# A four-layer convolution chain on one core: the third layer begins on three corner tiles, and setup and group change are reordered

## The chip, the cores and the metric

The kernel runs on one core of one Trainium2 chip. The metric is the device time of one execution in microseconds (us). Three timed runs of the kernel before gave a median of 4181.64 us (4180.39 to 4184.05).

## The reference, cut to what matters

The input x has 8 images of 32 channels with 128 x 128 pixels. Four layers follow each other, each with a normalisation over every image and channel (`_gn`) in front and its input added behind:

```python
def _gn(v, G=32, eps=1e-05):          # G = channels: mean and variance over one whole image plane
    ...
    return ((g - m) / jnp.sqrt(s + eps)).reshape(v.shape)

x = x + _L0_conv_ref(_gn(x), ...)     # 3x3 per channel, weights = sigmoid(mean of x @ w1.T + b1)
x = x + _L1_conv_ref(_gn(x), ...)     # 18 offsets by a 3x3 conv, clipped to +-1, deformable 3x3 conv
x = x + _L2_conv_ref(_gn(x), ...)     # Haar DWT, 3x3 depthwise, 1x1, 3x3 conv on 128 channels, gelu, inverse DWT
x = x + _L3_conv_ref(_gn(x), ...)     # 3x3 conv of signs with binarised weights, PReLU, 1x1 skip
```

A layer's normalisation needs the mean and the variance of whole image planes, so no layer can begin before the layer ahead of it is done for that image group.

## The kernel before, in words

The 8 images are worked in NG = 2 groups of GB = 4 images; 4 x 32 channels fill the 128 partitions, and X, the group's four image planes, stays in SBUF through all four layers. Each engine runs a program of its own, written by hand in the order in which it is to run; semaphores join them. The groups are a loop on each engine (`Fori(0, NG)`); inside it the layers follow each other. All other working tiles share one area of SBUF, `arena`, whose parts are cut anew for each stage (`cut[0] = 0`), so two stages that lie over each other cannot overlap in time.

**Setup.** ACT's queue loads the weights, SP's queue loads three of four parts of the first group's X (2 MB each) and the small vectors. Seven weight blocks are then turned by TensorE: DVE spreads a block into the one tile `S` (L1314), PE transposes it into PSUM banks 0 to 2 (L1036), ACT copies it out (L855). DVE waits for PE before it fills `S` again and PE waits for ACT before it writes the banks again. While PE transposes, DVE takes statistics of the X parts (L1288). Then come products of weights (L1041 to L1071), with a last copy on ACT (L864). After it SP loads the fourth part of X (L500) and the row stacks of the first layer (L547), because `ring0`, which holds these stacks, lies over the setup's tiles. DVE takes the statistics of the fourth part, `statistics` aggregates (L1385), PE forms the mean products (L1086, L1090), ACT the sigmoid (L881), and the first layer begins (L1108).

**First layer.** 16 tiles of 8 rows; each needs a stack of shifted rows by DMA (L547). The stack of tile i from the fourth on waits for the conv of tile i - 3.

**Second layer.** 16 tiles with 24 steps each; nothing in it is touched by the change.

**Third layer.** First the normalised X is taken apart into four "corners" (the four pixels of each 2 x 2 square). Eight corner tiles of 16 rows (NS = 8) are made in two buffers `cs`: ACT makes two corners of a tile (L970, L972), DVE two (L1380), SP stores the tile in DRAM with four DMAs (L645). A tile waits until the store of the tile two ahead of it has landed. When all eight have landed, SP loads for each image and each of N2 = 4 row tiles a 18-row piece `ct` (L655), POOL makes four combinations of it in V1 (L464 to L469), PE does the first convolution (L1234 with conv1T), ACT and DVE read it out (L983, L1598 to L1604), and DVE makes the inputs V2 of the second convolution from it (L464 to L469, called on DVE). The second convolution (L1234 with conv2T) follows for the same image. `cs` lies over V2.

**Fourth layer.** 8 tiles of 16 rows, in halves. ACT takes signs (L1009), SP stacks them (L666, four DMAs per tile), PE convolves (L1273, L1277), ACT and DVE finish (L1016, L1017, L1657, L1660), SP stores each half (L673). The result tile `ost` has two buffers: DVE waits until the store of the half two ahead has landed. After tiles 1, 3 and 5 SP loads a quarter of the next group's X over the rows that are done (L500), and after certain halves DVE takes its statistics. `load_rows(i // 2, ds(1 - g, 1))` does the same in the last group, where nothing uses it. The fourth quarter is loaded at the head of the next turn of the group loop.

## Time and profile before

| what | value |
|---|---|
| median of three timed runs | 4181.64 us |
| profiled execution | 4180.09 us, of which span 4178.2 us |
| busy share of the span | PE 85%, DVE 76%, POOL 52%, ACT 17% |
| first matmul of the first layer, group one | 102.89 us |
| first matmul of the third layer, group one and two | 1548.20 us and 3604.19 us |
| fourth layer, first and last half read out by DVE, group one | 2022.40 us and 2125.36 us |
| the same, group two | 4073.55 us and 4172.27 us |

Rows of the trace are read as: start in us, duration in us, engine, line of the kernel, operation, output <- input with partitions x elements, number of instructions, and in brackets how long the engine sat idle ahead of it and what ended that idle time. An engine's busy share over the span is a mean over stages with different limits; what counts for a change is which wait ends last at the place that it touches.

### The profile page before, as it was taken

What the parts mean: (1) busy time and instruction counts of PE and PEld (TensorE: products, weight loads), DVE (VectorE), ACT (ScalarE), POOL (GpSimd) and SP (SyncE); (2) the same over time, 40 slices, a digit from 0 to 9 for tenths busy, and PEclk for the clock granted to TensorE, in tenths of its full rate; (3) what the DMA queues carried; (4) which work ended last, traced back from release to release, by engine and by line L of the source; (5) the groups of instructions that cost most, each with busy time, mean ns of one, the idle gap of its engine ahead of it and who ended that gap; (6) DMA issues with size and microseconds to landing.
All of it is one profiled execution on the core that took longest, in us unless ns stands there. A gap on an engine that the chain in (4) does not pass through costs nothing. (4 is left out here: it accounts for less than half of the span.)

```text
span 4178.2 us, 76672 instructions
## 1 busy us (share of the span) xinstructions
PE 3558.6 (85%) x24952; PEld 1103.2 (26%) x24952; DVE 3176.8 (76%) x3195; ACT 728.8 (17%) x788; POOL 2187.6 (52%) x1158
## 2 busy tenths in 40 slices
PE   3865799999999959996767649999999999599948
PEld 2222122222222214442223212222222222244413
DVE  5768688888888857776356868888888888477665
ACT  1366000000000021111323730000000000321114
POOL 3373677777778732220005627777878777322100
PEclk9887899999999979998879869999999999799969
DMA  5877999999999940000777969999999998310027
GB/s 151 212 286 273 285 314 310 315 311 315 315 316 311 315 165 24 25 22 0 206 198 208 339 231 311 323 307 313 315 311 318 314 314 271 124 29 23 0 47 233
DMA packets 293722, 940.07 MB, mean 225 GB/s; under 512 B 47240, under 2 KB 80080, under 8 KB 292176
## 3 DMA queue, kind: packets, MB, share of 16 engines
q1 hardware_dynamic: 292720, 937.67, 70.3%
q8 instruction: 89, 1.46, 0.1%
q10 hardware_dynamic: 864, 0.54, 0.1%
q14 instruction: 49, 0.40, 0.0%
HBM read 749.21 MB, written 153.41 MB: 216 GB/s over the span
## 5 line engine op out<-in xcount | busy, mean ns | idle before, releaser
L1558 DVE SCALAR_TENSOR_TENSOR arena<-ps,arena 128x1024 f32<-128x1024 f32 x1536 | 1791.2, 1218 | 282.8 <-PE ps L1165 220.0
L802 POOL TENSOR_TENSOR arena<-arena 128x1024 f32<-128x1024 f32 x768 | 1664.8, 2187 | 570.8 <-PE ps L1191 324.3
L1191 PE MATMUL ps<-arena,wq 128*32 128x512 f32 (+1 forms) x10752 | 1317.0, 600 | 0.0
L1165 PE MATMUL ps<-arena,sel 108*128 108x512 bf16 (+1 forms) x3072 | 839.8, 384 | 55.7 <-DMA arena<-product_splits 34.5
L1165 PEld LDWEIGHTS ps<-arena,sel 108*128 108x128 bf16 (+1 forms) x3072 | 205.4, 97 | 956.5 <-DVE arena L1558 569.4
L1234 PE MATMUL ps<-arena,conv1T 128*128 128x512 f32 x768 | 352.2, 621 | 121.6 <-POOL arena L469 100.3
L1191 PEld LDWEIGHTS ps<-arena,wq 128*32 128x32 f32 (+1 forms) x10752 | 272.4, 109 | 673.3 <-issue 619.6
L959 ACT ACTIVATE arena<-ps 128x512 f32<-128x512 f32 x128 | 76.5, 597 | 2069.7 <-PE ps L1191 2069.7
L1234 PE MATMUL ps<-arena,conv2T 128*128 x768 | 353.0, 620 | 29.2 <-DVE arena L1599 29.2
L464 POOL TENSOR_TENSOR arena<-arena 128x576 f32<-128x576 f32 x32 | 47.8, 1495 | 507.6 <-DVE arena L464 498.0
L1632 DVE TENSOR_TENSOR X<-ps,X 32x512 f32 x256 | 273.4, 1068 | 10.4 <-PE ps L1257 6.4
L768 POOL TENSOR_TENSOR X<-arena 128x1024 f32<-128x1024 f32 x32 | 77.5, 2422 | 352.2 <-DVE arena L1470 352.2
L1234 PEld LDWEIGHTS ps<-arena,conv1T 128*128 128x128 f32 x768 | 152.8, 200 | 320.2 <-issue 293.9
L1124 PE MATMUL ps<-arena,woffT 32*32 32x512 f32 x4608 | 185.2, 681 | 34.6 <-ACT arena L900 25.2
L1234 PEld LDWEIGHTS ps<-arena,conv2T 128*128 128x128 f32 x768 | 152.3, 199 | 227.4 <-issue 227.4
L1108 PE MATMUL ps<-arena,w0S 96*32 96x512 f32 x1536 | 185.9, 641 | 22.5 <-issue 20.3
L1288 DVE BATCH_NORM_STATS2 bnst<-X 128x6 f32<-128x512 f32 (+1 forms) x280 | 182.7, 683 | 26.1 <-DMA X<-in_x_dram 21.8
L1135 PE MATMUL ps<-arena,swap 128*128 128x512 bf16 x192 | 73.9, 545 | 124.7 <-DVE arena L1493 124.6
L1273 PE MATMUL ps<-arena,w3S 96*32 96x512 bf16 x2304 | 143.1, 394 | 41.5 <-DMA arena<-arena 30.4
L1657 DVE SCALAR_TENSOR_TENSOR arena<-arena,vec 128x1024 f32<-128x1024 f32 x32 | 41.1, 1284 | 146.9 <-ACT arena L1017 113.7
L1598 DVE TENSOR_TENSOR arena<-arena,ps 128x512 f32<-128x512 f32 x64 | 43.7, 683 | 129.5 <-PE ps L1234 121.3
L784 POOL TENSOR_TENSOR arena<-arena 128x1188 f32<-128x1188 f32 x32 | 87.3, 2727 | 102.9 <-DMA padded_images<-arena 91.0
(179 smaller groups left out, 2458.4 us busy)
## 6 DMA issues: line engine op xcount, KB each, us to landing
arena<-offset_halves SPq DMA_DIRECT2D x768, 512.0 KB, 7.2
arena<-padded_images SPq DMA_DIRECT2D x1024, 164.8 KB, 5.5
padded_images<-arena SPq DMA_DIRECT2D x128, 528.0 KB, 5.4
arena<-padded_images SPq DMA_DIRECT2D x128, 494.2 KB, 6.3
arena<-in_x_dram SPq DMA_DIRECT2D x88, 384.0 KB, 8.9
arena<-arena SPq DMA_DIRECT2D x64, 438.4 KB, 7.8
offset_splits<-arena SPq DMA_DIRECT2D x32, 768.0 KB, 4.0
X<-in_x_dram SPq DMA_DIRECT2D x11, 2048.0 KB, 10.9
```

Of the source, the lines that this page charges most:

```text
L768: po.tensor_tensor(X[:, PADR + i * R0:PADR + (i + 1) * R0, :], y[u], r[u], ALU.add).then_inc(x0_done, 1)
L784: po.tensor_tensor(E[u], flat[:, at + LW:at + LW + EROWS * LW], flat[:, at:at + EROWS * LW], ALU.subtract).then_inc(diff_step, 1)
L802: po.tensor_tensor(A[x % NA], cf[t % NCF], window(1 + kind, b, tap), ALU.mult)\
L1108: last = nc.tensor.matmul(rows(banks(2 * (i % 4) + h)[C * b:C * b + C]), w0S[0:3 * C, b, ky, :], stk0[i % NSTK][0:3 * C, b, at:at + R1, :] ...
L1124: last = nc.tensor.matmul(rows(banks(b)[C * j:C * j + C]), woffT[lo:lo + C, t, :], xq[x][lo:lo + C, a:a + 4, 1 + t % 3:1 + t % 3 + W], sta ...
L1165: last = nc.tensor.matmul(banks(2 * (n % RING) + h), sel[0:k_rows, tap, b % GP, :], st[kind][e][0:k_rows, PX1 * h:PX1 * h + PX1], start=Tr ...
L1191: last = nc.tensor.matmul(rows(banks(6 + b % 2))[C * q:C * q + C], weights, source, start=of_unit < 2, stop=of_unit >= NITEMS // GB - 2)
L1234: last = nc.tensor.matmul(banks(k).rearrange("p (h t) -> p h t", t=T2), weights[:, y, k, :], source[:, k, ds(y, R2) if conv == 0 else ds(R ...
L1273: nc.tensor.matmul(rows(banks(2 * h + n)[C * b:C * b + C]), w3S[0:3 * C, term, ky, :], sgnk[i % NSGN][b][0:3 * C, at + ky:at + ky + 4, 0:W ...
L1288: nc.vector.bn_stats(bnst[:, ds(c, 1), :].rearrange("p a b -> p (a b)"), X[:, ds(c * 4 + PADR, 4), :].rearrange("p h w -> p (h w)")).then_ ...
L1558: stt(out=A[x % NA], in0=rows(banks(2 * (n % RING), 2)), scalar=0.0, in1=window(1 + kind, b, tap), op0=ALU.max, op1=ALU.mult).then_inc(dve ...
L1632: last = nc.vector.tensor_tensor(dst, banks(4 + 2 * u + par)[C * k:C * k + C, :].rearrange("p (h t) -> p h t", t=T2), dst, ALU.add)
```

## The change

**Setup.** X is loaded in eight parts of 16 rows (XPARTS = 8, 1 MB each), all of them at the start. DVE takes the statistics of parts 0 to 5 ahead of its wait for the weights, those of parts 6 and 7 behind the third and fourth weight block. The tile `S` and the PSUM banks of the transposes exist twice, so block n may be filled while block n - 1 is transposed. The statistics' end and the mean products stand ahead of the products for the third layer. `ring0` moves to the end of `arena`, clear of the weight tiles that are still needed, and the first row stacks wait only for the seventh transpose (`blocks_turned`).

**Third layer.** `cs` moves behind the layer's other tiles. SP stores three corner tiles, waits for them, loads the first piece, stores two more, loads the second piece, and so on. ACT and DVE make five corner tiles ahead of the first convolution, two behind its first tile and one behind its second. POOL no longer waits for the stores.

**Group change.** The group loop is written out on every engine. In the fourth layer of group one, SP loads a 1 MB part after each of the first seven tiles and the eighth behind the last store; DVE takes statistics after halves 4, 6, 8, 10, 12, 14 and 15. In the last group there are no such loads and statistics.

```diff
+        RING0 = GB * (NSTK * R0 + 2) * W
+        S = [take(TAPS, P) for _ in range(2)]
-        XPARTS = 4
+        XPARTS = 8
-        STATS_AFTER = (6, 7, 10, 11, 13, 14)
+        STATS_AFTER = (4, 6, 8, 10, 12, 14, 15)
+        CORNERS_FOR = [min(2 * n + 3, NS) for n in range(N2)]
+        CORNERS_BY = [min(2 * n + 5, NS) for n in range(N2)]
...
-            for k in range(XPARTS - 1):
+            for k in range(XPARTS):
                 load_rows(k, slice(0, 1))
...
-                sy.wait_ge(o_ready, 2 + N0 * g)
-                load_rows(XPARTS - 1, ds(g, 1))
+            for g in range(NG):
+                if g:
+                    load_rows(XPARTS - 1, slice(g, g + 1))
                 for i in range(N0):
                     if i == 0:
-                        sy.wait_ge(setup_act, 4)
+                        sy.wait_ge(blocks_turned, NTURN)
...
+                stored = 0
+                for n in range(N2):
+                    for i in range(stored, CORNERS_FOR[n]):
+                        store_corners(i)
+                    stored = CORNERS_FOR[n]
                     for u in range(2):
-                        i = 2 * j + u
...
-                    hold(sy, cor_stored[u], COR0 * (1 + NS // 2 * (g + 1)))
+                        hold(sy, cor_stored[u], COR0 * (1 + NS // 2 * g + (stored + 1 - u) // 2))
+                    load_corners(0, n // 2, n % 2)
...
-                    if i % 2 and i // 2 < XPARTS - 1:
-                        load_rows(i // 2, ds(1 - g, 1))
+                    if g + 1 < NG and i < XPARTS - 1:
+                        load_rows(i, slice(g + 1, g + 2))
...
-                for u in range(2):
-                    hold(po, cor_stored[u], COR0 * (1 + NS // 2 * (g + 1)))
...
+            def means(g):
+                pe.wait_ge(l0_step, L0_STEPS * g + 1)
...
+            means(0)
             nc.tensor.transpose(ps[:, 0:P], nat_pw, ident[:, :]).then_inc(blocks_turned, 1)
...
+            for n in range(XPARTS - 2):
+                ve.wait_ge(x_loaded[n], 16)
+                for c in range(4 * n, 4 * n + 4):
+                    image_stats(c)
             ve.wait_ge(w_turned_loaded, W_TURNED)
...
             for n, (used, view, dst) in enumerate(turned):
-                if n:
-                    ve.wait_ge(blocks_turned, n)
+                if n > 1:
+                    ve.wait_ge(blocks_turned, n - 1)
...
+            moments(0)
             ve.wait_ge(blocks_copied, NTURN + 2)
...
+                made = 0
+                for n in range(N2):
+                    for i in range(made, CORNERS_BY[n]):
+                        make_corners(i)
+                    made = CORNERS_BY[n]
+                    if n == 0:
+                        hold(ve, edges_ready, 3 * g + 2)
+                    first_conv(g * GB, n, n % 2)
```

`store_corners`, `load_corners`, `make_corners`, `first_conv` and `moments` hold the lines that stood in the loops before. What it does to the order on SP at the head of the third layer (corners: the DRAM copy of the corner tiles; arena: the SBUF tiles `cs` and `ct`). Before, one turn of the store loop and the head of the load loop:

```order
L645 DMA corners<-arena 128x528
L638 REGISTER_ALU
L638 COMPARE_AND_BRANCH
L491 ISA
L650 UNCONDITIONAL_BRANCH
L650 ISA
L655 ISA
L655 DMA arena<-corners 32x1188
```

Now:

```order
L653 DMA corners<-arena 128x528 x12
L660 DMA arena<-corners 32x1188 x4
L653 DMA corners<-arena 128x528 x8
L660 DMA arena<-corners 32x1188 x4
L653 DMA corners<-arena 128x528 x8
L660 DMA arena<-corners 32x1188 x4
L653 DMA corners<-arena 128x528 x4
L660 DMA arena<-corners 32x1188 x4
```

Four DMAs are one tile: three tiles are stored ahead of the first load, then two, two and one. On DVE the corner operations (L1380 before, L1443 now) stood in a loop of their own ahead of the convolution. Now they stand in the first image's convolution (`ps` is PSUM; the last four rows of each convolution tile make V2):

```order
L1443 TENSOR_SCALAR arena<-X,mv,rstd 128x8x32 x20
L1638 TENSOR_TENSOR arena<-arena,ps 128x512
L1639 TENSOR_TENSOR arena<-arena,ps 128x512
L1642 TENSOR_TENSOR arena<-arena,ps 128x16x32
L1644 TENSOR_TENSOR arena<-arena,ps 128x16x32
L469 TENSOR_TENSOR arena<-arena 128x512
L472 TENSOR_TENSOR arena<-arena 128x512
L473 TENSOR_TENSOR arena<-arena 128x512
L474 TENSOR_TENSOR arena<-arena 128x512
L1443 TENSOR_SCALAR arena<-X,mv,rstd 128x8x32 x8
L1638 TENSOR_TENSOR arena<-arena,ps 128x512
```

Four corner operations are one tile, so five tiles stand ahead of the first read-out and tiles 5 and 6 behind its V2. On PE, in the setup, before (L1058: the transpose for the third layer's 1x1 weights; L1086 and L1090: the mean products, in the group loop):

```order
L1054 MATMUL ps<-arena 96x288 x3
L1058 MATMUL ps<-ident,arena 128x128
L1062 MATMUL ps<-ident,arena 128x128 x9
L1064 MATMUL ps<-vec,arena 128x1
L1071 MATMUL ps<-arena,idwt 128x512 x3
L1083 UNCONDITIONAL_BRANCH
```

Now:

```order
L1081 MATMUL ps<-arena 96x288 x3
L1088 MATMUL ps<-mb,rep 96x4
L1092 MATMUL ps<-avg,w1T 128x1 x9
L1097 MATMUL ps<-ident,arena 128x128
L1101 MATMUL ps<-ident,arena 128x128 x9
L1103 MATMUL ps<-vec,arena 128x1
L1110 MATMUL ps<-arena,idwt 128x512 x3
```

The mean products stand ahead of the third layer's weight products, and the jump into the group loop is gone.

## Rows read from the trace of the kernel before

**Rows 1.** Timeline of the setup, 0 to 130 us; columns as told above.

```profile
28.04 0.39 DVE L1293 TENSOR_SCALAR arena<-arena 128x288 f32<-128x288 f32 x1 [28.04 <-DMA arena<-in_L_conv_skip_w_dram]
...
60.16 0.15 DVE L1324 TENSOR_SCALAR vec<-vec 128x1 f32<-128x1 f32 x1
...
66.84 0.47 PE L1058 MATMUL ps<-ident,arena 128*128 128x128 f32 x1
...
82.12 1.45 ACT L864 ACTIVATE conv1T<-ps 128x1536 f32<-128x1536 f32 x1 [10.93 <-PE ps L1071]
...
85.25 4.84 DVE L1288 BATCH_NORM_STATS2 bnst<-X 128x6 f32<-128x512 f32 x8 [8.41 <-DMA X<-in_x_dram]
...
93.11 3.98 PE L1090 MATMUL ps<-avg,w1T 128*128 128x1 f32 x18
...
102.89 24.29 PE L1108 MATMUL ps<-arena,w0S 96*32 96x512 f32 x192 [0.99 <-DVE w0S L1455]
```

**Rows 2.** Groups by line, DVE, 32 to 61 us: busy us, mean ns, idle before.

```profile
L1288 DVE BATCH_NORM_STATS2 bnst<-X 128x6 f32<-128x512 f32 x24 | 14.8, 681 | 0.2
L1314 DVE COPY arena<-arena 32x288 f32<-32x288 f32 (+1 forms) x20 | 9.2, 458 | 0.2
L1314 DVE CAST arena<-arena 32x288 f32<-32x288 bf16 x8 | 3.6, 454 | 0.1
```

**Rows 3.** Timeline at the head of the third layer, group two, 3535 to 3660 us.

```profile
3567.50 1.76 DVE L1380 TENSOR_SCALAR arena<-X,mv,rstd 128x256 f32 x4 [5.24 <-DMA corners<-arena]
...
3575.53 1.76 DVE L1380 TENSOR_SCALAR arena<-X,mv,rstd 128x256 f32 x4 [3.52 <-DMA corners<-arena]
...
3594.35 63.03 SPq L655 DMA_DIRECT2D arena<-corners  x32
...
3599.39 1.16 POOL L464 TENSOR_TENSOR arena<-arena 128x576 f32<-128x576 f32 x1 [4.85 <-DMA arena<-corners]
...
3604.19 43.14 PE L1234 MATMUL ps<-arena,conv1T 128*128 128x512 f32 x96 [50.26 <-POOL arena L469]
...
3617.34 0.69 DVE L464 TENSOR_TENSOR arena<-arena 128x512 f32 x1 [0.18 <-DVE arena L1604]
...
3647.17 13.04 PE L1234 MATMUL ps<-arena,conv2T 128*128 x30
```

**Rows 4.** Busy time by stretch: PEclk is the granted share of 2.4 GHz.

```profile
3604.00:3607.00 3.00, 2.81 (x4) 1.27 (x5) 0.00 (x0) 0.00 (x0) 3.00 (x4) 0.50 0.59 165
```

**Rows 5.** Timeline of DVE in the fourth layer, group one.

```profile
2022.40 1.29 DVE L1657 SCALAR_TENSOR_TENSOR arena<-arena,vec 128x1024 f32<-128x1024 f32 x1 [25.58 <-ACT arena L1017]
...
2047.30 1.29 DVE L1657 SCALAR_TENSOR_TENSOR arena<-arena,vec 128x1024 f32<-128x1024 f32 x1 [3.73 <-ACT arena L1017]
...
2125.36 1.28 DVE L1657 SCALAR_TENSOR_TENSOR arena<-arena,vec 128x1024 f32<-128x1024 f32 x1 [1.13 <-ACT arena L1017]
```

**Rows 6.** Timeline of PE in the fourth layer, group one.

```profile
2086.71 2.13 PE L1273 MATMUL ps<-arena,w3S 96*32 96x512 bf16 x36
...
2094.41 4.03 PE L1273 MATMUL ps<-arena,w3S 96*32 96x512 bf16 x36 [4.51 <-DVE arena L1660]
...
2100.37 3.07 PE L1273 MATMUL ps<-arena,w3S 96*32 96x512 bf16 x36
```

**Rows 7.** Timeline of SP's queue and DVE at the group change.

```profile
2128.20 0.33 SPq L673 DMA_DIRECT2D out_dram<-arena  x1
2132.65 0.36 SPq L500 DMA_DIRECT2D X<-in_x_dram  x1
...
2141.34 4.84 DVE L1288 BATCH_NORM_STATS2 bnst<-X 128x6 f32<-128x512 f32 x8 [13.38 <-DMA X<-in_x_dram]
```

**Rows 8.** Timeline of DVE in the fourth layer, group two.

```profile
4073.55 1.28 DVE L1657 SCALAR_TENSOR_TENSOR arena<-arena,vec 128x1024 f32<-128x1024 f32 x1 [25.94 <-ACT arena L1017]
...
4172.27 1.28 DVE L1657 SCALAR_TENSOR_TENSOR arena<-arena,vec 128x1024 f32<-128x1024 f32 x1 [1.13 <-ACT arena L1017]
```

**Rows 9.** DMA issues, 1990 to 2170 us: KB each, median us to landing.

```profile
arena<-arena SPq DMA_DIRECT2D x32, 438.4 KB, 7.7
```

More of the change, by code:

```diff
@@ L166, in build @@
         nat_w1 = take(TAPS, C)
-        nat_def = take(C, TAPS)
-        nat_w3 = take(C * TAPS)
         nat_skip = take(C)
@@ L198, in build @@
         r = [take(R0, W) for _ in range(2)]
+        GAP0 = cut[0]
+        cut[0] = ARENA - RING0
+        ring0 = take(GB, NSTK * R0 + 2, W)
+        stk0 = [ring0[:, :, R0 * n:R0 * n + R0 + 2, :] for n in range(NSTK)]
         cut[0] = 0
@@ L759, in _ @@
             po.sem_inc(v1_ready, 2)
-            with po.Fori(0, NG) as g:
+            for g in range(NG):
                 for i in range(N0):
@@ L809, in _ @@
                 last.then_inc(edges_ready, 1)
-                for u in range(2):
-                    hold(po, cor_stored[u], COR0 * (1 + NS // 2 * (g + 1)))
                 po.memset(V2[:, :, 0:1, :], 0.0)
@@ L875, in _ @@
             ac.sem_inc(acc_ready, 2)
-            with ac.Fori(0, NG) as g:
-                deviation(LAYERS * g)
+            for g in range(NG):
+                if g:
+                    deviation(LAYERS * g)
                 ac.wait_ge(norm_ready, LAYERS * g + 1)
@@ L1000, in _ @@
                                   .then_inc(gel_ready, 1)
+                made = 0
[3 more added lines that the diff above has]
+                    made = CORNERS_BY[n]
+                    first_bank(0, g * GB, n, n % 2)
+                second_conv(g * GB)
+                with ac.Fori(1, GB) as b:
+                    bq = g * GB + b
+                    with ac.Fori(0, N2 // 2) as j:
+                        for u in range(2):
+                            first_bank(0, bq, 2 * j + u, u)
+                    second_conv(bq)
                 deviation(LAYERS * g + 3)
@@ L1057, in _ @@
             last.then_inc(perms_turned, 1)
+            def means(g):
+                pe.wait_ge(l0_step, L0_STEPS * g + 1)
+                nc.tensor.matmul(banks(7)[0:3 * C, 0:GB], rep3[:, :], mb[:, :], start=True, stop=True)\
+                  .then_inc(padm_ready, 1)
+                pe.wait_ge(avg_ready, g + 1)
+                for t in range(TAPS):
+                    last = nc.tensor.matmul(ps[:, 6 * BANK + t:6 * BANK + t + 1], w1T[:, t, :], avg[:, :],
+                                            start=True, stop=True)
+                last.then_inc(dyn_ready, 1)
+            means(0)
             nc.tensor.transpose(ps[:, 0:P], nat_pw, ident[:, :]).then_inc(blocks_turned, 1)
@@ L1082, in _ @@
             pe.sem_inc(conv3_done, 3)
-            with pe.Fori(0, NG) as g:
-                pe.wait_ge(l0_step, L0_STEPS * g + 1)
-                nc.tensor.matmul(banks(7)[0:3 * C, 0:GB], rep3[:, :], mb[:, :], start=True, stop=True)\
-                  .then_inc(padm_ready, 1)
-                pe.wait_ge(avg_ready, g + 1)
-                for t in range(TAPS):
-                    last = nc.tensor.matmul(ps[:, 6 * BANK + t:6 * BANK + t + 1], w1T[:, t, :], avg[:, :],
-                                            start=True, stop=True)
-                last.then_inc(dyn_ready, 1)
+            for g in range(NG):
+                if g:
+                    means(g)
                 pe.wait_ge(l0_step, L0_STEPS * g + 3)
```

236 lines of the change are left out of this document (121 added, 115 removed).

## The prediction

> **What bounds the kernel now.** I read the page first: PE and DVE are busy nearly everywhere, and the slices in which PE falls to nothing are the setup, the head of the third layer (twice) and the change of group. The second layer, which takes most of the span, is not touched, so the change can win only in those gaps, and each is a barrier: what ends earlier there moves everything behind it. The timeline of the setup [rows 1] shows five things in a line: DVE waits 28.04 for weights, turns blocks until 60.16, weight products run until ACT ends at 82.12 + 1.45 = 83.57, only then comes the last quarter of X (8.41 of waiting), statistics and mean products, and the first conv starts at 102.89. At the head of the third layer [rows 3] DVE and PE wait for stores of corner tiles, then for one load, then for POOL; PE stands still for 50.26. In the fourth layer [rows 5, 8] the first half is read out at 2022.40 (group one) and 4073.55 (group two), the sixteenth at 2125.36 and 4172.27; four undisturbed steps take 2047.30 - 2022.40 = 24.90, so 6.22 each, and the time above 15 x 6.22 = 93.4 is stall. At the group change [rows 7] SP, DVE and the load follow each other.
>
> I work against the profiled execution, 4180.09 (span 4178.2 and 1.9 around it), 1.6 below the median of the three runs, which is within what they scatter.
>
> **The change part by part.**
>
> *Setup, the turned blocks.* Now 24 statistics (14.8) and the block copies (9.2 + 3.6 = 12.8) fill DVE's 27.6 us [rows 2], each statistic beside a transpose. With two tiles the copies need not wait for the transposes. All 24 move into DVE's wait for the weights: 24 x 0.605 (from the 4.84 for eight [rows 1]) = 14.5, inside 28.04 if 6 MB of X land by about 25. The eight of the last quarter, which came at 85.25, take their place between the blocks. Left are 12.8 + 4.84, plus about 0.5 of waiting for PE: 18.2, so 9.4 less. The last blocks' transpose and copy, hidden under a statistic before, now stand in the open: I take 2.1 back by estimate, since PE's next row (66.84) came only 6.7 behind DVE's 60.16. PE then reaches that row 7.3 earlier, at 59.5.
>
> *Setup, the means.* They now stand ahead of the weight products on PE, and those wait: about 1.9 of DVE's copies out of PSUM, the 3.0 from aggregation to products (93.11 less 85.25 + 4.84) and the 3.98 of the products: 8.9. ACT then ends at 83.57 - 7.3 + 8.9 = 85.2. Behind it only sigmoid, scaling and 24 small matmuls are left; before they took 102.89 - (93.11 + 3.98) = 5.8, and the edge cells that lay among them are ready earlier, while a table load of ACT that was hidden now shows; I take 5.6. First conv at 90.8: gain 12.1. The row stacks no longer wait for ACT but only for the seventh transpose, and land long before. The first layer itself is paced by its stack loads, and the fourth stack waits for the first conv, so it is only shifted.
>
> The price is two more MB of X beside the weights. No row shows them together, so I bound it: nothing, if the weights' small pieces slip between, or the whole 8.7 that 2 MB took from issue to landing in rows 7. I take 0.6, near nothing, since three quarters of X already travel beside the weights in rows 1. Gain 11.5, ends 3 and 14.
>
> *Head of the third layer, twice.* Corner tiles come in pairs of 8.03 (3567.50 to 3575.53 [rows 3]), about 3 of making and 5 of storing. The third store has landed at 3575.5; the load that was issued at 3594.35 can go then, 18.8 earlier. It takes 5.0 and POOL 4.8 (3599.39 to 3604.19): PE starts at 3585.4 instead of 3604.19. But the order on DVE gives much of it back. The load of the third piece needs corner tiles 5 and 6, and DVE makes these only behind the first tile's V2. V2 begins 13.2 behind PE's start (3617.34 less 3604.19) and takes 4 x 0.61 = 2.5; two corner tiles take 2 x 1.76 = 3.5; store 5.1; load 5.0; POOL 4.8. That is 34.1, so PE starts its third tile at 3585.4 + 34.1 + about 1 of handing over = 3620.5, although it is done with two tiles at 3585.4 + 22.5 = 3607.9 (half of the 43.1 for four, and 1 more for the slow start). PE stands for 12.6. After standing still it starts slow: the granted clock is 0.50, the 1.2 GHz level, in the first 3 us behind the 50 us gap [rows 4], and 36 matmuls take 4.03 instead of 2.13 behind a gap of only 4.51 [rows 6]. So the last two tiles also take 22.5: the first convolution of image one ends at 3643.0 against 3647.17. Gain 4.1; I take 3.5 per group, 7 in all. Piece four is hidden: tile 7 is made behind the second V2 and is loaded while PE works on the third tile. If only half of that chain were real, 10 per group would be left; if the second piece came late as well (its two stores stand behind the first load on SP), about 6 more would go: ends -3 and 10 per group. ACT's corners hide under PE.
>
> *Fourth layer, group one.* Stall now 2125.36 - 2022.40 - 93.4 = 9.6, with three loads of 2 MB ahead of the last half. Then there are seven of 1 MB. A tile's signs take about 8 (four DMAs in 7.7 to landing [rows 9]), two stores of 0.5 MB and one load of 1 MB by estimate 3 and 3 (from 8.7 for 2 MB [rows 7], less some 2 of latency, halved): 14 per tile against PE's 12.45, for five tiles, so the queue falls behind by about 7, of which the first tiles' slack takes some. I take 5.6 of stall, a gain of 4. Ends: all of it gone (9.6) and as much again (-9.6).
>
> *Group change.* SP issues the last store by 2128.53 and the load only at 2132.65 [rows 7]: 4.1, the turn of the loop. Written out, the load follows at about 2129. It has 1 MB instead of 2, so 8.7 becomes about 5.2, and 4 statistics (2.4) follow instead of 8 (4.84). End of statistics 2128.7 + 5.2 + 2.4 = 2136.3 instead of 2146.2: I take 9.5, ends 8 and 11. The statistics of part 6 lie in the wait.
>
> The Trainium skill, page "Runtime: NRT & Kernel Launch", section "Instruction fetch mechanics", says that a taken branch to a target outside the fetched window stalls the engine for a fetch; by it the 4.1 are the jump's and go. Were they SP's own time, the sum would be 4.1 higher, 4147. Against this part speaks the page "DMA: Bandwidth & Descriptors", section "Measured (HBM→SBUF, 128 partitions, SWDGE, issued from GpSimd)": small transfers are inefficient, 1 MB taking 6.15 us. By it the part lands 1 later than I take, and the sum would be 4144; these rows show only 2 MB loads.
>
> *Fourth layer, group two.* No loads and statistics are left. Stall 4172.27 - 4073.55 - 93.4 = 5.3 [rows 8], which goes whole, since signs and stores alone need 11 of PE's 12.45 per tile. Ends 4 and 5.7.
>
> Sum: 11.5 + 7 + 4 + 9.5 + 5.3 = 37.3; 4180.09 - 37.3 = 4142.8, forecast 4143. Second layer, read-outs and inner loops: unchanged, nothing.
>
> **The rivals.**
>
> *The early start is kept whole.* If the corners were made without holding up the loads, each group would win 18.8 instead of 3.5: 30.6 more, 4112. For it speaks the 50.26 of standing PE; against it the order on DVE, which puts tiles 5 and 6 behind the first V2. 0.05.
>
> *The early start is given back whole.* The second piece is late too, PE stands twice: -3 instead of 3.5 per group, 13 less, 4156. For it: the stores of tiles 3 and 4 are issued behind the first load; against it: they have 12 of PE's first tile to cover 5.1 + 5.0 + 4.8. 0.14.
>
> *Weights come late.* The two extra MB delay them by the full 8.7: 8 less, 4151. For it: everything in the setup hangs on one wait of 28.04; against: X and weights overlap already. 0.11.
>
> *Slower: the fourth layer of group one chokes on its loads.* Each of the seven loads makes PE stand as the worst wait does now: 4.51, and 1.90 + 0.94 for two groups at the low clock [rows 6], 7.35. Seven are 51.5, less the 9.6 of now, 41.9 lost against 33.3 won elsewhere: 4188.7. It decides the sign from six loads on. For it: 14 of transfers per 12.45; against: three of the seven come where signs are no longer stacked or little is queued. 0.03.
>
> *A gap is not on the path.* If the setup's earlier conv were eaten by the first layer's stack loads, 11.5 less: 4154. Against it: those loads hang on the first conv. 0.03.
>
> **How the numbers follow.** The sum as it stands has 0.60, with 4133 to 4153 as its own range. The ends of the terms, drawn together as independent, and the neighbouring rivals at 4151 to 4156 give 4126 to 4162 for 8 in 10; left out are the full early start below and the choked fourth layer above. A measurement of this kernel can tell 0.2%, 8.4 us, from no change. Faster by more than that is all below 4173: the forecast (0.60) and all rivals but the slower one (0.05 + 0.14 + 0.11 + 0.03): 0.93. Within 0.2%: 0.04, for several mishaps of the kinds above together. Slower: 0.03.
>
> **What would show it.** First conv near 91; PE's first third-layer matmul about 19 earlier behind the corners' start, then a wait of some 12 on POOL ahead of its third tile, and the second convolution only 3 to 4 earlier; stall in the fourth layer near 5 in group one and none in group two; the last part's statistics about 8 behind the last half. Wrong it is if DVE waits for the weights until well behind 30, if PE has no gap behind the second tile, or if DVE waits for stores in each tile of group one's fourth layer.

## The result, and the profile after

The changed kernel takes 4132.3 us (median of four runs, 4124.98 to 4138.44) against 4181.52 before, a ratio of 0.9881 with a 95% interval of 0.9863 to 0.9898: 49 us less, where 37 were forecast. Run again later, beside the kernel before, it took 4133.78 against 4179.40 (0.9896, 0.9874 to 0.9917). The profiled execution is the slowest of the first four, 4138.44 (span 4136.4).

The setup of the changed kernel, from its timeline (start, duration, engine, line, operation, then the idle time before it and what ended it):

```profile
30.14 0.38 DVE L1330 TENSOR_SCALAR arena<-arena 128x288 f32<-128x288 f32 x1 [6.42 <-DMA arena<-in_L_conv_skip_w_dram]
...
55.03 0.15 DVE L1361 TENSOR_SCALAR vec<-vec 128x1 f32<-128x1 f32 x1
...
64.89 1.01 DVE L1388 BATCH_NORM_AGGREGATE mv<-bnst 128x2 f32<-128x192 f32 x1
...
71.59 0.45 PE L1097 MATMUL ps<-ident,arena 128*128 128x128 f32 x1
...
86.11 1.45 ACT L885 ACTIVATE conv1T<-ps 128x1536 f32<-128x1536 f32 x1 [10.19 <-PE ps L1110]
...
93.12 7.17 PE L1141 MATMUL ps<-arena,w0S 96*32 96x512 f32 x40 [0.89 <-DVE w0S L1497]
```

Against [rows 1]: the weights come 2.1 later (30.14 for 28.04), the blocks end 5.1 earlier (55.03 for 60.16), ACT's last copy comes 4.0 later (86.11 for 82.12), and the first conv is 9.8 earlier (93.12 for 102.89).

The head of the third layer in group two, timelines of DVE, SP's queue, POOL and PE:

```profile
3536.85 1.76 DVE L1443 TENSOR_SCALAR arena<-X,mv,rstd 128x256 f32<-128x256 f32 x4 [4.24 <-DMA corners<-arena]
...
3544.54 1.74 SPq L660 DMA_DIRECT2D arena<-corners  x4
...
3549.55 1.16 POOL L469 TENSOR_TENSOR arena<-arena 128x576 f32<-128x576 f32 x1 [20.02 <-DMA arena<-corners]
...
3554.35 23.49 PE L1267 MATMUL ps<-arena,conv1T 128*128 128x512 f32 x48 [29.64 <-POOL arena L474]
...
3568.29 0.69 DVE L469 TENSOR_TENSOR arena<-arena 128x512 f32<-128x512 f32 x1
...
3570.71 3.44 DVE L1443 TENSOR_SCALAR arena<-X,mv,rstd 128x256 f32<-128x256 f32 x8
...
3580.16 1.73 SPq L660 DMA_DIRECT2D arena<-corners  x4
...
3584.93 1.16 POOL L469 TENSOR_TENSOR arena<-arena 128x576 f32<-128x576 f32 x1 [20.01 <-DMA arena<-corners]
...
3589.72 22.87 PE L1267 MATMUL ps<-arena,conv1T 128*128 128x512 f32 x48 [11.88 <-POOL arena L474]
3612.42 7.89 PE L1267 MATMUL ps<-arena,conv2T 128*128 x18
```

PE now stands 29.64 instead of 50.26 [rows 3], works through two tiles, stands again for 11.88, and goes on. The chain behind that second wait is the forecast one: V2 at 3568.29, then corner tiles 5 and 6 at 3570.71, their stores, the third load at 3580.16, POOL at 3584.93.

DVE's read-outs in the fourth layer, group one, a row of busy time by stretch (length, PE, PEld, DVE, ACT, POOL, granted clock, DMA share, GB/s), and the first and last read-out of group two:

```profile
1999.43 1.28 DVE L1708 SCALAR_TENSOR_TENSOR arena<-arena,vec 128x1024 f32<-128x1024 f32 x1 [24.56 <-ACT arena L1043]
...
2025.39 1.29 DVE L1708 SCALAR_TENSOR_TENSOR arena<-arena,vec 128x1024 f32<-128x1024 f32 x1 [4.67 <-DMA out_dram<-arena]
...
2078.63 1.28 DVE L1708 SCALAR_TENSOR_TENSOR arena<-arena,vec 128x1024 f32<-128x1024 f32 x1 [6.56 <-DMA out_dram<-arena]
...
2096.01 1.29 DVE L1708 SCALAR_TENSOR_TENSOR arena<-arena,vec 128x1024 f32<-128x1024 f32 x1 [1.25 <-ACT arena L1043]
...
2025.39:2084.84 59.45, 56.56 (x692) 21.19 (x688) 35.91 (x40) 25.39 (x21) 0.00 (x0) 1.00 0.95 286
...
4037.20 1.29 DVE L1708 SCALAR_TENSOR_TENSOR arena<-arena,vec 128x1024 f32<-128x1024 f32 x1 [24.57 <-ACT arena L1043]
...
4130.61 1.28 DVE L1708 SCALAR_TENSOR_TENSOR arena<-arena,vec 128x1024 f32<-128x1024 f32 x1 [3.62 <-ACT arena L1043]
```

In group one the sixteenth read-out is 96.58 behind the first, 3.2 over the undisturbed 93.4 (9.6 before, [rows 5]); in group two 93.41, no stall at all (5.3 before, [rows 8]).

The group change, SP's queue and DVE, and the stretch from the load's issue to the statistics:

```profile
2099.09 0.43 SPq L509 DMA_DIRECT2D X<-in_x_dram  x1
2099.63 2.88 SPq L556 DMA_DIRECT2D arena<-X  x4
2102.55 5.79 SPq L556 DMA_DIRECT2D arena<-in_x_dram  x3
...
2106.39 2.47 DVE L1321 BATCH_NORM_STATS2 bnst<-X 128x6 f32<-128x512 f32 x4 [5.40 <-DMA X<-in_x_dram]
...
2099.09:2106.39 7.30, 0.00 (x0) 0.00 (x0) 1.90 (x5) 0.00 (x0) 0.00 (x0) 0.50 0.94 272
```

The load now follows the last store at once; in [rows 7] 4.1 lay between. But it takes 7.30 from issue to the statistics that wait for it.

And a stage that the prediction had left out: the 32 statistics at the end of the third layer, in group one, of the kernel before (first two rows) and of the changed one:

```profile
1969.38 0.69 DVE L1288 BATCH_NORM_STATS2 bnst<-X  x1 [0.46 <-DVE X L1632]
1970.42 22.79 DVE L1288 BATCH_NORM_STATS2 bnst<-X  x31 [0.34 <-issue]
```
```profile
1952.17 19.09 DVE L1321 BATCH_NORM_STATS2 bnst<-X  x32 [0.46 <-DVE X L1683]
```

The text of this loop is not touched. It takes 23.8 before and 19.1 after, and everything waits for it: the fourth layer's normalisation needs these statistics.

The span of both profiled executions is cut here at PE's first and last rows of a layer and at DVE's rows `nmr`. Such a row (`nmr<-mv,rstd`, minus the mean times the reciprocal deviation) is the last step of a layer's normalisation. The account (us):

| stretch | forecast gain | before | after | gain |
|---|---|---|---|---|
| start to first conv | 11.5 | 102.89 | 93.12 | 9.8 |
| nmr of third layer to second convolution, group one | 3.5 | 89.81 | 84.18 | 5.6 |
| the same, group two | 3.5 | 89.50 | 83.99 | 5.5 |
| last inverse transform to nmr of fourth layer, both groups | 0 | 40.88 + 40.25 | 36.14 + 36.14 | 8.9 |
| from there to the first read-out, both groups | 0 | 27.46 + 27.82 | 26.44 + 26.45 | 2.4 |
| stall in the fourth layer, group one | 4 | 9.6 | 3.2 | 6.4 |
| last read-out to nmr of group two | 9.5 | 22.55 | 14.58 | 8.0 |
| stall in the fourth layer, group two | 5.3 | 5.3 | 0 | 5.3 |
| sum of these | 37.3 | | | 51.9 |
| the other stretches (first, second, rest of third layer) | 0 | | | -10.2 |

The last line is no part of the change. The second layer of group two took 1288.67 before and 1294.54 here, but 1289.81 when the changed kernel ran again (last experiment); over all kernels below it lay between 1287.4 and 1294.5, and the first layer between 101 and 117. The 2.4 on the line of the first read-out is no sure gain either: in the changed kernel and its variants below this stretch takes 26.4 to 26.5 in thirteen cases and 28.0 to 28.1 in eleven, whatever the edit (27.5 to 28.3 in the two profiles with the order of before). So a median gain of 49 stands for terms that add up to about 50, and the 10 lost elsewhere in this one execution are scatter.

### The profile page after: what moved, and what is told of

Its sections match the earlier page's. It is cut to its first block and busy times, and to the rows that moved or that the text cites. A ratio compares the mean times of both kernels' runs of the same rounds, so it can differ in the third digit from the quotient of the medians.

```text
span 4136.4 us, 75042 instructions
## 1 busy us (share of the span) xinstructions
PE 3560.3 (86%) x24952; PEld 1103.1 (27%) x24952; DVE 3152.6 (76%) x3171; ACT 676.4 (16%) x747; POOL 2181.0 (53%) x1159
## 5 line engine op out<-in xcount | busy, mean ns | idle before, releaser
L1683 DVE TENSOR_TENSOR X<-ps,X 32x512 f32 x256 | 273.7, 1069 | 10.2 <-PE ps L1290 6.1
L1321 DVE BATCH_NORM_STATS2 bnst<-X 128x6 f32<-128x512 f32 (+1 forms) x256 | 161.7, 680 | 15.8 <-DMA X<-in_x_dram 14.2
L1638 DVE TENSOR_TENSOR arena<-arena,ps 128x512 f32<-128x512 f32 x64 | 43.8, 684 | 143.9 <-PE ps L1267 139.4
L801 POOL TENSOR_TENSOR arena<-arena 128x1188 f32<-128x1188 f32 x32 | 86.4, 2700 | 109.0 <-DMA padded_images<-arena 97.1
```

The costliest lines, as they stand in the source:

```text
L801: po.tensor_tensor(E[u], flat[:, at + LW:at + LW + EROWS * LW], flat[:, at:at + EROWS * LW], ALU.subtract).then_inc(diff_step, 1)
L1321: nc.vector.bn_stats(bnst[:, ds(c, 1), :].rearrange("p a b -> p (a b)"), X[:, ds(c * 4 + PADR, 4), :].rearrange("p h w -> p (h w)")).then_ ...
L1683: last = nc.vector.tensor_tensor(dst, banks(4 + 2 * u + par)[C * k:C * k + C, :].rearrange("p (h t) -> p h t", t=T2), dst, ALU.add)
```

## The experiments

Ratios are to the kernel before in the same runs, whose median was 4177 to 4179 and whose single runs lay between 4162 and 4191. A few us of one stage are therefore read from the trace, not from the time.

**Corner tiles 5 and 6 made early**

```diff
-        CORNERS_BY = [min(2 * n + 5, NS) for n in range(N2)]
+        CORNERS_BY = [7, NS, NS, NS]
```

> Edit to the changed kernel: DVE and ACT make corner tiles 5 and 6 (and 7 behind the first V2) ahead of the first tile's outputs instead of behind them. Theory (order on DVE): behind its fifth corner tile DVE stands 16.5 for PE (1508.2 to 1524.65), and the stores of tiles 3 and 4 land in that time; tiles 5 and 6 can be made by about 1518, be stored by 1524, loaded by 1529 and turned into factors by 1534, before PE is through with two tiles (1539.9). PE's wait on POOL ahead of its third tile (12.25 and 11.88) goes to nothing, the two slow ends of that gap with it, and the second convolution of image one starts about 12 earlier in each group: 24 less than the changed kernel, near 4108. Rival (the third piece hangs on the transfers, not on DVE's order): the four more stores stand in SP's queue ahead of the third load, as now, and PE still waits 8 or more: at most 8 less in all, 4124. Rival (the early tiles hold up DVE): the waits for stores put the first V2 off, and the first convolution ends later than now: 4132 or more.

Measured: 4099.47 (4094.83 to 4113.81), ratio 0.9819 (0.9803 to 0.9835). PE and DVE at the head of the third layer, group one:

```profile
1512.63 33.79 PE L1267 MATMUL ps<-arena,conv1T 128*128 128x512 f32 x72 [30.00 <-POOL arena L474]
1546.74 10.56 PE L1267 MATMUL ps<-arena,conv1T 128*128 128x512 f32 x24 [0.32 <-POOL arena L474]
1557.14 3.17 PE L1267 MATMUL ps<-arena,conv2T 128*128 x7
```
```profile
1510.67 4.64 DVE L1443 TENSOR_SCALAR arena<-X,mv,rstd 128x256 f32<-128x256 f32 x8 [6.71 <-DMA corners<-arena]
...
1520.91 0.69 DVE L1638 TENSOR_TENSOR arena<-arena,ps 128x512 f32<-128x512 f32 x1 [5.60 <-PE ps L1267]
```

The second wait has shrunk from 12.25 to 0.32. DVE made both tiles and still waited 5.60 for PE before its first read-out. From nmr to the second convolution it is now 70.8 and 69.8 in the two groups instead of 84.2 and 84.0. By the trace that is 27.6 less than in the changed kernel, for 24 expected. The medians differ by 33; by the ratios, each to the kernel before in the same runs, it is 26 to 32. The theory on DVE's order holds, both rivals fall, and this version beats both kernels.

**All corner tiles first**

```diff
-        CORNERS_FOR = [min(2 * n + 3, NS) for n in range(N2)]
-        CORNERS_BY = [min(2 * n + 5, NS) for n in range(N2)]
+        CORNERS_FOR = [NS] * N2
+        CORNERS_BY = [NS] * N2
```

> Edit to the changed kernel: all eight corner tiles are made and stored before the first piece is loaded, as before; setup, group change and fourth layer stay changed. Theory (only the head of the third layer hangs on it): from nmr of the third layer to the second convolution 89.7 per group again, not 84.1, so 11 slower than the changed kernel, 4143; the 32 statistics at the end of the third layer stay at 19.1 and ACT at 8 table loads in the third layer, since neither hangs on the order of the corner tiles. Rival (the whole shortening of the third layer, 10.6 in group one, is the corners' doing): 20 slower, 4152, statistics at 23.9 again. Rival (the early start is worth nothing, the gain is the earlier clock or chance): within 3 of the changed kernel.

Measured: 4129.84 (4126.46 to 4139.83), ratio 0.9892 (0.9877 to 0.9907), which the time alone can't tell from the changed kernel. PE, group one:

```profile
1533.06 44.23 PE L1267 MATMUL ps<-arena,conv1T 128*128 128x512 f32 x96 [47.81 <-POOL arena L474]
1577.13 20.76 PE L1267 MATMUL ps<-arena,conv2T 128*128 x48
```

From nmr to the second convolution: 88.2 and 86.4. In five profiles of kernels that have the changed order (the changed one twice, and those with means late, one block tile and six parts first) it is 82.3 to 85.0, mean 83.3; in the kernel before 89.8 and 89.5. So the order itself is worth 4.0 per group. Another 2.4 comes with the rest of the change: with the order of before, the pairs of corner tiles follow each other at 7.6, 7.5 and 7.5 here and at 8.7, 8.0 and 7.8 in the kernel before (group two). Their making and stores are written out instead of in loops, which is the likely cause; no run changes that alone. My expectation of 89.7 was that much too high. The end of the third layer stayed at 36.1, so it does not hang on the corners. Nor do ACT's table loads in the convolutions of this layer, 48 before, 8 in the changed kernel and 8 here; they lie in ACT's waits.

**Kernel before, 32 statistics written out**

```diff
-                with ve.Fori(0, HW // BANK) as n:
+                for n in range(HW // BANK):
                     image_stats(n)
```

> Edit to the kernel before: the loop over the 32 statistics at the end of the third layer is written out, 32 instructions in a row for each turn of the group loop; nothing else. Theory (the turn of this loop on DVE's sequencer paces it in the kernel before: 0.74 from one to the next, where the engine needs 0.60): the 32 take 19.1 instead of 23.9, 4.7 in each of two groups, 9.4 less than before: 4172. Rival (the statistics are slow because of something else that runs beside them, or because of the data's place): the spacing stays 0.74, the time 4181. Rival (the loop is quick or slow by chance of each run): the kernel before shows both, and the difference is within 2.

Measured: 4169.93 against 4178.84, ratio 0.9984 (0.9972 to 0.9996), so 2 to 12 less.

```profile
1966.37 19.09 DVE L1288 BATCH_NORM_STATS2 bnst<-X 128x6 f32<-128x512 f32 x32
```

19.09 in the kernel before too, once nothing jumps; from last inverse transform to nmr 35.8 in both groups instead of 40.9 and 40.3. The loop's turn on DVE's sequencer was the pace, and its shortening is a gain of the changed kernel that has nothing to do with what was meant.

**Loop nested once more**

```diff
-                with ve.Fori(0, HW // BANK) as n:
-                    image_stats(n)
+                if g:
+                    with ve.Fori(0, HW // BANK) as n:
+                        image_stats(n)
+                else:
+                    with ve.Fori(0, 1):
+                        with ve.Fori(0, HW // BANK) as n:
+                            image_stats(n)
```

> Edit to the changed kernel: for group one the loop over the 32 statistics at the end of the third layer stands inside another loop of one turn, as it stood inside the loop over groups before; for group two it stays as changed. Theory (a turn of a loop on DVE's sequencer is longer where it is nested): spacing 0.73 to 0.75 in group one, 23 in all, and 0.594 in group two. Rival (the turn depends on where the loop lies among DVE's instructions, not on the nesting): 0.594 in both groups, 36.1 from last inverse transform to nmr in both.

Measured: 4126.17, one run.

```profile
1946.80 19.08 DVE L1321 BATCH_NORM_STATS2 bnst<-X  x32 [0.53 <-DVE X L1683]
```

The nested loop of group one is as quick as the other, so nesting as such is not it. What makes a turn of the same loop take 0.73 to 0.75 in the kernel before and at most 0.594 (where the engine is the limit) in every kernel made from the changed one stays open. Its place among DVE's instructions is one thing left, the long outer loop with two turns another, and no run tests either. The Trainium skill, page "Runtime: NRT & Kernel Launch", section "Instruction fetch mechanics", has a taken branch stall where its target is outside the fetched window; that would fit a cost that depends on the place, but the runs neither show nor exclude it.

**Short loads for group two** (only the first of each part's 16 rows is loaded, so the second group works on other data)

```diff
-                sy.dma_start(X[:, PADR + XR * k:PADR + XR * k + XR, :],
+                many = 1 if group.start else XR
+                sy.dma_start(X[:, PADR + XR * k:PADR + XR * k + many, :],
```

> Edit to the changed kernel: each load of group two's image parts brings only the first of its 16 rows, so the second group works on mostly old rows; all waits and the number of loads stay. Theory (bytes of the loads hold up the stores in the fourth layer of group one, and the landing at the group change): stall there 3.2 to below 1, DVE's waits for stores in five tiles gone, the last part lands 3 behind its issue instead of 7.3: together 6 to 7 less than the changed kernel, near 4126. Rival (the statistics put between the halves, or the number of transfers, make the waits): stall stays at 3.2, only the landing gets shorter, 4 less.

Measured: 4118.35 (4117.63 to 4118.83), ratio 0.9859. Busy time in the middle of the fourth layer, group one:

```profile
2024.60:2079.00 54.40, 54.40 (x678) 20.62 (x674) 34.02 (x38) 24.78 (x21) 0.00 (x0) 1.00 0.83 217
```

DMA share 0.83 instead of 0.95, PE busy without a gap, stall 0.0 with the same statistics in the same places; the last part lands 2.75 behind its issue instead of 7.30, and nmr of group two comes 10.0 behind the last read-out instead of 14.6. The landing:

```profile
2097.92 2.47 DVE L1322 BATCH_NORM_STATS2 bnst<-X 128x6 f32<-128x512 f32 x4 [0.84 <-DMA X<-in_x_dram]
```

It is the bytes that hold up group one. The median is 14 below the changed kernel's, where 6 to 7 were expected. Of that the trace has 7.7 at these two places; the rest is not theirs (the second layer of group two is 1287.6 here and 1294.5 in the first profile of the changed kernel).

**Loads on ACT's queue** (added to the first experiment)

```diff
                     prelu_parts(i)
+                    if g + 1 < NG:
+                        hold(ac, sgn_ready, g * N3 + min(i + 3, N3))
+                        hold(ac, o_ready, 2 + g * N0 + i * 2 + 2)
+                        ac.dma_start(X[:, PADR + XR * i:PADR + XR * i + XR, :],
...
-                    if g + 1 < NG and i < XPARTS - 1:
-                        load_rows(i, slice(g + 1, g + 2))
```

> Edit to the kernel with corner tiles 5 and 6 made early (first experiment): the eight loads of group two's image parts are issued by ACT behind each tile's read-out, on ACT's own DMA queue, instead of by SP between the stores. Theory (a store of the fourth layer waits behind the load that stands ahead of it in SP's queue): DVE's waits for stores in group one go, stall from 7.1 (3.2 in the changed kernel) to below 1.5, and the last part, with no stores ahead of it in its queue, lands some 2 earlier: 5 to 8 less than the first experiment, 4092 to 4095. Rival (the bytes alone fill the 16 engines, whatever the queue): stall and landing stay, 4099. Rival (ACT, which now waits for DVE's last read-out of each tile, comes late with the next signs): stall grows past 10, 4103 or more.

Measured: 4099.46, the same as the first experiment (4099.47). DVE's longest wait in the stage and the last part's landing:

```profile
2031.70 1.29 DVE L1709 SCALAR_TENSOR_TENSOR arena<-arena,vec 128x1024 f32<-128x1024 f32 x1 [7.43 <-DMA out_dram<-arena]
...
2100.42 2.47 DVE L1322 BATCH_NORM_STATS2 bnst<-X 128x6 f32<-128x512 f32 x4 [4.66 <-DMA X<-in_x_dram]
```

The stall is 7.4 (7.1 there), and stores are still waited for although no load stands ahead of them in SP's queue. The last part, issued at 2093.48, lands in 6.9 (7.5 there, 2 less expected). The theory on the queue's order falls, and what remains is the rival on bytes, which the short loads bear out.

**Means late**

```diff
-            moments(0)
...
-            means(0)
...
-                if g:
-                    means(g)
+                means(g)
```

> Edit to the changed kernel: statistics and mean products of group one stand behind the weight products again, on DVE, ACT and PE; all else as changed. Theory (the move shifts the same chain from behind the weight products to ahead of them, and wins little by itself): the weight products end some 7.5 earlier, about 80, and the 12.8 from aggregation to first conv of before follow: first conv at 92 to 94, as in the changed kernel (91.4 to 93.1). Rival (the move is worth what the prediction gave, 19.3 to 5.6 behind ACT at the price of 8.9): first conv at 97 to 98.

```profile
92.61 12.79 PE L1137 MATMUL ps<-arena,w0S 96*32 96x512 f32 x92 [0.89 <-DVE w0S L1492]
```

Measured: 4125.89, one run. First conv at 92.61, among the 91.1 to 93.1 of the kernels with the changed setup. The theory holds: moving the means ahead of the weight products is worth nothing by itself.

**One block tile** (with the same on ACT and DVE)

```diff
-                    last = nc.tensor.transpose(ps[:, at:at + P], S[n % 2][:, t, :], ident[:, :])
+                    last = nc.tensor.transpose(ps[:, at:at + P], S[0][:, t, :], ident[:, :])
...
-                if n > 1:
-                    pe.wait_ge(blocks_copied, n - 1)
+                if n:
+                    pe.wait_ge(blocks_copied, n)
```

> Edit to the changed kernel: the blocks are turned through one tile and one place in PSUM again, so each copy waits for the transpose before it; the statistics stay where the change put them. Theory (the second tile is what makes the blocks short): with only two sets of statistics among the blocks, the transposes stand in the open; blocks take 30 or more instead of 20.4, first conv at 101 to 104. Rival (the gain is the statistics' move, the tiles matter little): blocks 22 to 24, first conv at 95 or 96.

```profile
61.16 0.15 DVE L1361 TENSOR_SCALAR vec<-vec 128x1 f32<-128x1 f32 x1
...
98.35 6.88 PE L1141 MATMUL ps<-arena,w0S 96*32 96x512 f32 x36 [0.89 <-DVE w0S L1497]
```

Measured: 4133.80, one run. The blocks take 27.3 (33.89 to 61.16) instead of 20.4 and the first conv is at 98.35, between what theory and rival gave: the second tile is worth 5 to 7 of the setup's 10 or so.

**Six parts of X ahead of the weights**

```diff
-            for k in range(XPARTS):
+            for k in range(XPARTS - 2):
                 load_rows(k, slice(0, 1))
...
+            for k in range(XPARTS - 2, XPARTS):
+                load_rows(k, slice(0, 1))
```

> Edit to the changed kernel: SP loads six of the eight image parts ahead of the small weights and two behind them. Theory (the two more MB beside the weights put their landing off by 2.1): DVE's first weight step at 28.0 instead of 30.1, first conv 2 earlier, 89 to 91. Rival (the weights are late for another reason): still 30, first conv 91 to 93.

```profile
26.08 0.60 DVE L1332 TENSOR_SCALAR arena<-arena 128x288 f32<-128x288 f32 x1 [2.23 <-DMA arena<-in_L_conv_skip_w_dram]
...
88.93 16.61 PE L1143 MATMUL ps<-arena,w0S 96*32 96x512 f32 x120 [0.90 <-DVE w0S L1499]
```

Measured: 4118.44, one run. The first weight step is 4.1 earlier, twice what was expected, and the first conv at 88.93. In the three profiles that have this edit the step comes at 26.1 to 26.4, in the others with the changed setup at 30.0 to 30.6. The theory holds: eight MB ahead of the weights do delay them.

**Both**

> The changed kernel with two edits that are tried apart above: corner tiles 5 and 6 made early, and six of eight image parts loaded ahead of the small weights. Theory (the two lie in different stages behind barriers, so they add up): first conv at 89, 44.5 in each group from PE's first to its second convolution of image one, and 3 less than the first experiment: 4096. Rival (an earlier first conv is eaten by the first layer, which waits for its stack loads): 4099, as the first experiment.

Measured: 4099.43 (4085.96 to 4101.11), ratio 0.9803 (0.9778 to 0.9827); first conv at 88.5, 44.6 and 45.5 from PE's first to its second convolution. The stages add up in the trace; the 3 us more can't be told in the time.

**Taps first** (the taps are the first layer's 3x3 weights; the DVE, ACT and PE steps that make them, from the result of the mean products, `dyn`, to their spread form `w0S`, are moved ahead of the second weight products, in the kernel of **Both**)

```diff
+            taps_of(0)
             ac.wait_ge(blocks_turned, NTURN + 1)
...
+            pe.wait_ge(setup_act, 3)
+            taps_spread(0)
             pe.wait_ge(setup_ve, 12)
...
             moments(0)
+            first_taps(0)
```

> The kernel of e9_both, with the taps of group one (sigmoid on ACT, spread products on PE, their copy on DVE) ahead of the second set of weight products, whose result goes to other banks of PSUM, so that the first conv waits only for PE and no longer for ACT's copy, the table load and the taps behind it. Theory (in the setup the chain from the weight products over ACT, DVE and PE to the first conv is what counts): first conv at 83 to 85 instead of 89, and 4 to 5 less in all than e9_both, 4092. Rival (the first layer is paced by its row stacks, not by its first conv): first conv earlier, but the layer longer by as much, 4096.

Measured: 4091.22 (4078.92 to 4097.74), ratio 0.9797 (0.9773 to 0.9820), not apart from the one before.

```profile
76.65 0.55 DVE L1458 COPY w0S<-ps 96x384 f32<-96x384 f32 x1 [4.85 <-PE ps L1117]
```
```profile
82.93 5.49 PE L1128 MATMUL ps<-arena,idwt 128*128 128x512 f32 x6 [6.32 <-DVE arena L1485]
88.34 4.19 PE L1153 MATMUL ps<-arena,w0S 96*32 96x512 f32 x36
```

The expectation was wrong: first conv at 88.34, no earlier. DVE now waits 4.85 for the spread taps, only then prepares the second weights, and PE's product comes as late as ACT's copy and the taps had come. One wait was traded for another.

**The changed kernel again**, unedited

> The changed kernel once more, unedited, on the same chip as the other runs. Theory (what scatters from run to run lies in the two layers that are paced by loads from memory, and in the bytes of the fourth layer of group one, not in the parts that the change touches): setup to first conv 91 to 93.5, 84.2 per group from nmr of the third layer to the second convolution, 36.1 from the last inverse transform to nmr of the fourth layer, all as in its first profile; second layers anywhere from 1286 to 1295 and first layers from 102 to 113; median 4125 to 4133. Rival (the change itself made the second layer of group two slower): that layer is at 1294 again, and 1288 in the kernel before.

Measured: 4133.78 (4125.36 to 4136.65). First conv 91.09; 85.0 and 82.3 at the heads of the third layer; 36.1 at its ends; stall 2.8; second layers 1286.1 and 1289.8. The slow second layer of the first profile did not come again.

## Why the prediction was right where it was, and wrong where it was not

The time of 4132.3 lies in the range of 4126 to 4162, near its low end, and just below 4133 to 4153, the range of the sum as it stood; the likeliest value was 4143. The gain is 49 where 37 were forecast, so 12 more, and these are terms that were missing or too small.

- *Inner loops "unchanged, nothing"*: this is the step that failed. The loop of 32 statistics is unchanged in text and 4.4 per group faster, 8.9 in all, and writing it out in the kernel before does the same there (4.4 to 5.0 per group by the trace, 8.9 in the median). That is most of the difference. Why the untouched loop got quicker stays open.
- *Head of the third layer, 3.5 per group (4.1 worked out)*: the mechanism was right to the step: PE's start 20.7 and 20.6 earlier behind nmr (18.8 forecast), a second wait of 12.25 and 11.88 (12.6 forecast), on POOL, behind the forecast chain. The order is worth 4.0. The term was mis-sized: 3.5 taken, 6.4 measured over the five profiles, since the pairs of tiles got quicker too (7.5 to 7.6 apart, where the prediction had 8.03 from the kernel before), probably by writing out their loops, which it did not cost.
- *Setup, 11.5*: measured 9.8 in the first profile and 11.8 in the second, so the sum was good and its parts were not. Blocks were to take 18.2, and 2.1 were set aside for the last transpose behind them; they took 20.4 (34.63 to 55.03), and PE's products behind them ended 1.3 later against the blocks than before; weights were to be 0.6 late and were 2.1. The term on the means was right in its sum (19.3 less 5.6, at a price of 8.9, so 4.8; the chain from blocks to first conv went from 42.7 to 38.1) but wrong in its cause: with the means put back it is 37.6. What helps there is that the last quarter of X and its statistics come earlier, whatever order the means stand in: with the means put back, 12.9 lie between ACT's copy and the first conv, where 19.3 did before.
- *Fourth layer, group one, 4 (stall 5.6)*: stall 3.2 in the first profile, 1.2 to 7.1 in the nine others that kept full loads on SP's queue, mean of the ten 4.2. Before it was 9.6, and 7.5 in the other profile with the order of before. Within the ends. But the sign I named against it was badly chosen: DVE does wait for stores in five of the eight tiles, and almost nothing is lost, since the next half follows at once. The DMA share of 0.95 is the better sign: at 0.83, with short loads, the stall is gone.
- *Group change, 9.5*: 8.0. The 4.1 between last store and load went with the loop (SP's rows at 2099.09), and the statistics shrank as forecast. That it was a fetch behind the taken branch, as the prediction took from the Trainium skill, page "Runtime: NRT & Kernel Launch", section "Instruction fetch mechanics", fits this, but no run tells a fetch from other costs of the loop's turn. The failing term is the landing, 5.2 forecast, 7.3 measured. The estimate halved a transfer of 2 MB and left out what shares the engines with it. A store of 0.5 MB is now issued right ahead of it (4.4 ahead in the kernel before), and the row stacks right behind it, as before. At 272 GB/s, with the engines 0.94 busy, about 2 MB moved in the 7.30, by estimate, twice the load's own 1 MB; the load of 64 KB in the run with short loads landed in 2.75. What the store and the stacks each cost, no run takes apart. The Trainium skill, page "DMA: Bandwidth & Descriptors", section "Measured (HBM→SBUF, 128 partitions, SWDGE, issued from GpSimd)", has 6.15 for 1 MB; it warned in the right direction, and the trace, with 7.30 from issue to the waiting statistics, is above it.
- *Fourth layer, group two, 5.3*: 5.3, and no stall in any profile of the changed kernel. In the other profile with the order of before (statistics written out) the stall was 2.7. That the size came out exactly is luck; that the stall goes whole is not.
- *The rivals*: the early start kept whole was priced at 30.6 more. The change did not keep it, but with two tiles made earlier it does for the most part: 13.8 more per group by the trace, 27.6 in all. Weights did come late, by 2.1 and not by 8.7. A choked fourth layer did not come.

Not costed at all, and small: the first read-out of the fourth layer comes 1.0 and 1.4 sooner behind nmr in this execution, within the scatter told above.

## What to carry to other kernels

Ahead of a barrier, ask for each transfer which engine's program order releases its source: a pipelined start is worth only as much as the last piece that the order holds back, and moving two small steps into a wait that the engine has anyway gave more here (13.8 per group) than the pipeline itself (4.0). An edit that writes loops out changes loops elsewhere too: compare the spacing of each short loop in front of a barrier with its instruction's own duration, before and after. Where the DMA share of a stretch is near 1, look at the bytes: here, at 0.95, another queue changed nothing and fewer bytes took the whole stall away.

## What the runs showed of the hardware that was not expected

A short loop's turn on the sequencer can be the pace where its one instruction is short: 0.73 to 0.75 a turn against 0.594, for the same loop text. What decides it stays open.

DVE's steps on the same shape take 0.68 or 1.65, as POOL is idle or busy beside them. Of the 128 such steps from SBUF to SBUF in the changed kernel, 48 lie wholly beside a POOL instruction and take 1.65 to 1.70; the other 80 take 0.68 to 0.69. Steps of this shape that have one input in PSUM (L1638 to L1644) take 0.67 to 0.69 in either case. V2 of the first tile and of the third, and POOL beside the latter:

```profile
1531.53 0.68 DVE L473 TENSOR_TENSOR arena<-arena 128x512 f32<-128x512 f32 x1
...
1566.57 1.65 DVE L473 TENSOR_TENSOR arena<-arena 128x512 f32<-128x512 f32 x1
```
```profile
1566.13 1.54 POOL L469 TENSOR_TENSOR arena<-arena 128x576 f32<-128x576 f32 x1 [6.62 <-DVE arena L469]
```

The rest of the third layer differs by 4 us between the two groups of the same execution of the kernel before, by PE's busy time alone. Busy time by stretch, group one and group two:

```profile
1591.76:1994.90 403.14, 337.08 (x737) 146.38 (x735) 288.14 (x327) 68.32 (x84) 64.81 (x44) 0.90 0.05 14
...
3647.17:4045.70 398.53, 333.00 (x737) 144.77 (x735) 288.27 (x327) 68.32 (x84) 64.81 (x44) 0.91 0.05 14
```

The same 737 rows take 4.1 more at a mean granted clock of 0.90 than at 0.91. The difference lies at the start: in the first 48 us group one has a granted clock of 0.93 and group two 1.00, all of it at the 2.4 GHz level, in the next 50 they have 0.93 and 0.97. From second convolution to last inverse transform all kernels lie between 358.1 and 362.9, and no edit was seen to decide where.
